# Adjacency pieces taken in pairs through a deeper ring, two kept pieces instead of four, and the first message weight moved behind its aggregation, in a four-stage graph network

**Profile.** How to read it: one execution, slowest core, us unless ns; L and a number is a source line. 1 busy time by engine, 2 the same in 40 slices (tenths; PEclk the granted TensorE clock), 3 DMA queues, 4 the chain that set the end, 5 groups by cost and what they waited for, 6 DMA issues and landing times.

```text
span 1587.0 us, 22832 instructions
## 1 busy us (share of the span) xinstructions
PE 1569.3 (99%) x8007; PEld 1337.8 (84%) x8007; DVE 1363.3 (86%) x1785; ACT 1287.3 (81%) x1616; POOL 132.9 (8%) x117
## 2 busy tenths in 40 slices
PE   7999999999999999999999999999999999999998
PEld 7999987888788887888888888888888888888886
DVE  5477789999999999988998889888898888988986
ACT  7776777788787887888888888888788888888885
POOL 2200130130402303000000000000000000000000
PEclk9999999999999999999999999999999999999999
DMA  9999999999899998988998889998889898989995
GB/s 363 339 324 311 314 320 339 353 342 338 276 312 303 313 309 303 316 304 304 310 314 300 301 300 314 311 312 303 301 295 322 307 308 303 303 299 316 329 324 168
DMA packets 142676, 492.85 MB, mean 311 GB/s; under 512 B 15440, under 2 KB 23632, under 8 KB 142560
## 3 DMA queue, kind: packets, MB, share of 16 engines
q1 hardware_dynamic: 134160, 486.86, 88.9%
q10 hardware_dynamic: 7920, 3.93, 0.8%
q0 software_dynamic: 480, 0.59, 0.1%
HBM read 489.23 MB, written 2.10 MB: 310 GB/s over the span
## 4 chain that ended last, share of the span: by engine, by line
PE 81%; DVE 2%; issue 1%; POOL 0%; DMA 0%; ACT 0%; DVEq 0%
PE ps L946 25%; PE ps L933 25%; PE ps L936 25%; PE ps L1031 2%; DVE lo L653 1%; PE ps L1012 1%; PE ps L1014 1%; PE ps L1013 1%; POOL ring L863 0%; PE ps L996 0%; PE ps L975 0%; PE ps L989 0%; PE ps L982 0%; DVE rows L580 0%; DMA ring<-in_adj_t 0%
## 5 line engine op out<-in xcount | busy, mean ns | idle before, releaser
L653 DVE TENSOR_TENSOR lo<-ring,hi 128x1024 fp32r<-128x1024 f32 x784 | 949.0, 1226 | 122.2 <-ACT hi L417 83.0
L417 ACT ACTIVATE hi<-ring 128x1024 fp32r<-128x1024 f32 x784 | 824.1, 1060 | 205.8 <-PE ps L946 179.4
L933 PE MATMUL ps<-hi,h_lo 128*128 128x512 f32 x1792 | 560.6, 394 | 2.5 <-ACT hi L417 2.5
L946 PE MATMUL ps<-lo,h_hi 128*128 128x512 f32 x1792 | 554.7, 391 | 1.3 <-DVE lo L653 0.7
L936 PE MATMUL ps<-hi,h_hi 128*128 128x512 f32 x1792 | 553.4, 390 | 0.0
L946 PEld LDWEIGHTS ps<-lo,h_hi 128*128 128x128 f32 x1792 | 334.8, 188 | 76.4 <-DVE lo L653 7.5
L936 PEld LDWEIGHTS ps<-hi,h_hi 128*128 128x128 f32 x1792 | 336.7, 188 | 71.0
L933 PEld LDWEIGHTS ps<-hi,h_lo 128*128 128x128 f32 x1792 | 330.3, 188 | 66.1 <-issue 2.8
L902 PE MATMUL ps<-kept,ring 128*128 128x129 f32 x1472 | 181.1, 276 | 8.8 <-ACT kept L362 8.8
L902 PEld LDWEIGHTS ps<-kept,ring 128*128 128x128 f32 x1472 | 178.6, 193 | 8.7 <-issue 8.7
L403 ACT ACTIVATE hi<-ring 128x1024 fp32r<-128x1024 f32 x128 | 135.0, 1055 | 54.3 <-DMA ring<-in_adj 35.8
(11 more groups left out here) (99 smaller groups left out, 752.8 us busy)
## 6 DMA issues: line engine op xcount, KB each, us to landing
ring<-in_adj_t SPq DMA_DIRECT2D x784, 512.0 KB, 5.0
ring<-in_adj SPq DMA_DIRECT2D x128, 512.0 KB, 5.1
kept<-in_adj_t SPq DMA_DIRECT2D x16, 512.0 KB, 6.4
out<-xs ACTq DMA_DIRECT2D x8, 256.0 KB, 5.0
xs<-in_x ACTq DMA_DIRECT2D x7, 256.0 KB, 8.3
xs<-in_x SPq DMA_DIRECT2D x1, 256.0 KB, 3.4
mw<-in_L_gnn_uv_W POOLq DMA_DIRECT2D x3, 64.0 KB, 5.7
h_next<-in_L_gnn_vu_W POOLq DMA_DIRECT2D x2, 64.0 KB, 5.8
```

The lines of the kernel that those rows point to most:

```text
L417: eng.activation(hi[:, k % HI, :], piece_source(k, s, G), ACT.Copy).then_inc(hi_ready, 1)
L653: eng.tensor_tensor(lo[:, k % LO, :], piece_source(k, s, G), hi[:, k % HI, :].bitcast(F32), ALU.subtract).then_inc(lo_ready, 1)
L933: eng.matmul(acc(s % 2, h), b[:, k, :], hi[:, k % HI, h * BANK:(h + 1) * BANK], start=first, stop=False)
L946: op = eng.matmul(acc(s % 2, h), a[:, k, :], lo[:, k % LO, h * BANK:(h + 1) * BANK], start=False, stop=last)
```

**Old kernel.**

| | before |
|---|---|
| time, median of 3 runs | 1589.09 us (1588.25 to 1591.4) |
| profiled execution, own time | 1588.79 us |
| its span | 1587.0 us |
| TensorE (PE) busy | 1569.3 us, 99% |
| VectorE (DVE) busy | 1363.3 us, 86% |
| ScalarE (ACT) busy | 1287.3 us, 81% |
| GpSimd (POOL) busy | 132.9 us, 8% |
| DMA | 492.85 MB, mean 311 GB/s |
| chain of waits, PE | 81% |

**Computes.**

```python
h = relu(layernorm(x)); x = x + (adj.T @ h) / adj.sum(0)[:, None]      # message
h = relu(layernorm(x)); x = x + relu(norm1(adj + I) @ h @ W1)           # conv1
h = relu(layernorm(x)); x = x + relu(norm2(adj + I) @ (h @ W2.T + b2))  # conv2
u = relu(layernorm(x))
for _ in range(3):                    # norm1, norm2: D^-1/2 A D^-1/2, D the row sums
    v = mlp_uv(adj @ u)               # mlp: three layers, leaky ReLU of slope 0.01
    u = mlp_vu(adj @ v)
x = x + v                             # v of the third round; its u is not used
```

**Patch.**

- Pieces go in pairs. One ScalarE instruction makes `hi` of two pieces, one VectorE instruction `lo` of two; TensorE takes the eight products with `hi` of a pair and then the four with `lo`.
- The ring has 10 slots for 7, `hi` and `lo` have 6 for 4. In their room two of every 32 pieces are kept (30 and 31) for four (7, 15, 23, 31).
- In the message stage the column sums of the first 384 columns are taken in two halves, for even and odd pieces, and TensorE adds the halves.
- The second convolution's tail stores its normed rows as they are; the ReLU comes with the split. The turn and the weight are gone there. Pass 3 (`uv_first`) aggregates these rows, and its tail weighs the sums with the first matrix, one product of 512 columns for each half, ahead of the bias.

The core of the diff:

```diff
@@ -20,11 +20,11 @@
 HALVES = KT // TH
 
 
-KEPT = (7, 15, 23, 31)
+KEPT = (30, 31)
 STREAMED = tuple(k for k in range(KT) if k not in KEPT)
-RING = 7
-HI = 4
-LO = 4
+RING = 10
+HI = 6
+LO = 6
 
...
@@ -140,8 +140,9 @@
 
         def piece_sum(s):
 
-            to = cols[:, 1, 0:SPLIT, :] if s == SC - 1 else h_next[:, KT // 2 + (s - 1) * TH:KT // 2 + (s - 1) * TH + SPLIT, :]
-            return to.rearrange("p q f -> p (q f)")
+            if s == SC - 1:
+                return rows[:, :, 0:SPLIT, :].rearrange("p a q f -> p a (q f)")
+            return h_next[:, s * 2 * TH:s * 2 * TH + 2 * SPLIT, :].rearrange("p (a q) f -> p a (q f)", a=2)
 
         x_landed = sems("x_landed", HALVES)
         w_landed = sem("w_landed")
...
@@ -236,8 +239,8 @@
             superchunk(0, 0, 0, tails["start0"])
             rest(0, 0, "message")
             between()
-            for p, kind, end in ((1, "conv1", "message_end"), (2, "conv2", "conv1_end"), (3, "uv", "conv2_end"),
-                                 (4, "vu", "uv_end"), (5, "uv", "vu_end"), (6, "vu", "uv_end"), (7, "last", "vu_end")):
+            for p, kind, end in ((1, "conv1", "message_end"), (2, "conv2", "conv1_end"), (3, "uv_first", "conv2_end"),
+                                 (4, "vu", "uv_first_end"), (5, "uv", "vu_end"), (6, "vu", "uv_end"), (7, "last", "vu_end")):
                 base = p * SC
                 superchunk(base, p, 0, tails[end](base - 1, SC - 1))
                 rest(base, p, kind)
...
@@ -261,11 +264,15 @@
 
             return G - MLP0 * SC
 
-        def piece_source(k, s, G):
+        def pair_source(k, s):
 
             if k in KEPT:
-                return kept[:, bass.ds(s * len(KEPT) + KEPT.index(k), 1), :].rearrange("p a n -> p (a n)")
-            return ring[:, ring_slot(k), :]
+                return kept[:, s * len(KEPT):(s + 1) * len(KEPT), :]
+            return ring[:, ring_slot(k):ring_slot(k) + 2, :]
+
+        def pairs(G, k):
+
+            return ((G - SC) * KT + k) // 2 + 1
 
         def ring_slot(k):
 
...
@@ -311,31 +319,33 @@
                         eng.wait_ge(row_summed, n - RING + 1)
                     eng.dma_start(ring[:, n % RING, :], adj[k * P:(k + 1) * P, s * WIDE:(s + 1) * WIDE])\
                        .then_inc(ring_landed[n % RING], 16)
-                    if s == 0 and k in KEPT:
-                        load_kept(KEPT.index(k))
+                    if n in (2 * RING, 3 * RING):
+                        load_kept(n // RING - 2)
 
             def superchunk(G, p, s, steps):
                 if p == 0:
                     first_pass(s)
                     return
                 for k in range(KT):
-                    if p == 1 and (s * KT + k) % 9 == 4 and len(KEPT) + (s * KT + k) // 9 < SC * len(KEPT):
+                    at = len(KEPT) + (s * KT + k) // 14
+                    if p == 1 and (s * KT + k) % 14 == 11 and at < SC * len(KEPT):
                         eng.wait_ge(pieces_used, FIRST)
-                        load_kept(len(KEPT) + (s * KT + k) // 9)
+                        load_kept(at)
                     if k in KEPT:
                         continue
                     m = STREAMED.index(k)
                     if m >= RING:
-                        eng.wait_ge(lo_ready, (G - SC) * PER + STREAMED[m - RING] + 1)
+                        eng.wait_ge(lo_ready, pairs(G, STREAMED[m - RING]))
                     elif p == 1 and s == 0:
                         eng.wait_ge(pieces_used, FIRST - RING + m + 1)
                         eng.wait_ge(row_summed, FIRST - RING + m + 1)
                     else:
-                        eng.wait_ge(lo_ready, (G - SC - 1) * PER + STREAMED[len(STREAMED) + m - RING] + 1)
+                        eng.wait_ge(lo_ready, pairs(G - 1, STREAMED[len(STREAMED) + m - RING]))
                     eng.dma_start(ring[:, ring_slot(k), :], adj_t[k * P:(k + 1) * P, bass.ds(s * WIDE, WIDE)])\
                        .then_inc(ring_landed[ring_slot(k)], 16)
 
-            no_tails = dict.fromkeys(("message", "message_end", "conv1", "conv1_end", "conv2", "conv2_end", "uv", "uv_end",
+            no_tails = dict.fromkeys(("message", "message_end", "conv1", "conv1_end", "conv2", "conv2_end", "uv_first", "uv_first_end",
+                                      "uv", "uv_end",
                                       "vu", "vu_end", "last"), lambda G, s: {}) | {"start0": {}}
 
...
@@ -400,21 +412,24 @@
                         eng.wait_ge(pieces_used, n - HI + 1)
                     elif n >= HI:
                         eng.wait_ge(row_summed, n - HI + 1)
-                    eng.activation(hi[:, k % HI, :], ring[:, n % RING, :], ACT.Copy,
+                    eng.activation(hi[:, n % HI, :], ring[:, n % RING, :], ACT.Copy,
                                    accum_out=row_part[:, k, s:s + 1]).then_inc(row_summed, 1)
 
                 def bulk(k):
+                    if k % 2:
+                        return
                     n = G * PER + k
-                    if p in (1, 2) and k in diagonal(s):
-
-                        eng.wait_ge(diag_added, diagonal_count(p, k))
-                    elif k not in KEPT:
-                        eng.wait_ge(ring_landed[ring_slot(k)], 16 * ring_count(G, k))
-                    elif p == 1:
-                        eng.wait_ge(kept_landed[s * len(KEPT) + KEPT.index(k)], 16)
-
-                    eng.wait_ge(pieces_used, n - HI + 1)
-                    eng.activation(hi[:, k % HI, :], piece_source(k, s, G), ACT.Copy).then_inc(hi_ready, 1)
+                    for part in (k, k + 1):
+                        if p in (1, 2) and part in diagonal(s):
+
+                            eng.wait_ge(diag_added, diagonal_count(p, part))
+                        elif part not in KEPT:
+                            eng.wait_ge(ring_landed[ring_slot(part)], 16 * ring_count(G, part))
+                        elif p == 1:
+                            eng.wait_ge(kept_landed[s * len(KEPT) + KEPT.index(part)], 16)
+
+                    eng.wait_ge(pieces_used, n - HI + 2)
+                    eng.activation(hi[:, n % HI:n % HI + 2, :], pair_source(k, s), ACT.Copy).then_inc(hi_ready, 1)
                 run(sum_rows if p == 0 else bulk, steps)
 
             def copy_split(h, G, s):
...
@@ -483,10 +503,12 @@
                     op.then_inc(relu_ready[h], 1)
                 return step
 
-            def biased(i, kind):
+            def biased(i, kind, weighed=True):
                 def step(h, G, s):
 
-                    if i == 0:
+                    if not weighed:
+                        eng.wait_ge(first_done[h], mlp_turn(G) + 1)
+                    elif i == 0:
                         eng.wait_ge(pieces_used, (G + 1) * PER)
                     else:
                         eng.wait_ge(lin_done[i - 1][h], mlp_turn(G) + 1)
...
@@ -510,13 +532,15 @@
                 return lambda G, s: slots([(3, 5, biased(0, kind)), (9, 12, biased(1, kind)),
                                            (15, 18, biased(2, kind)), *more], G, s)
 
+            def mlp_first(*more):
+                return lambda G, s: slots([(3, 3, copy_acc), (6, 7, biased(0, 0, weighed=False)), (10, 13, biased(1, 0)),
+                                           (16, 19, biased(2, 0)), *more], G, s)
+
             def conv(d_inv, *more):
-                return lambda G, s: slots([(3, 4, copy_acc), (6, 14, relu_scaled(d_inv)), (15, 24, copy_norm), *more],
-                                          G, s)
+                return lambda G, s: slots([(3, 4, copy_acc), (6, 14, relu_scaled(d_inv)), *more], G, s)
 
             def conv_end(d_inv, *more):
-                return lambda G, s: slots([(3, 4, copy_acc), (6, 12, relu_scaled(d_inv)), (15, 21, copy_norm), *more],
-                                          G, s)
+                return lambda G, s: slots([(3, 4, copy_acc), (6, 12, relu_scaled(d_inv)), *more], G, s)
 
             def split_weights_hi():
 
...
-                "conv1": conv(d_inv1, (19, 28, scale_hw(False))),
-                "conv1_end": conv_end(d_inv1, (19, 25, scale_hw(True)), (20, 26, scaled_hi)),
-                "conv2": conv(d_inv2, (19, 28, store_next(hw_done, conv_turn, conv_next_ready, 1))),
-                "conv2_end": conv_end(d_inv2, (19, 25, tail_hi(hw_done, conv_turn))),
+                "conv1": conv(d_inv1, (15, 24, copy_norm), (19, 28, scale_hw(False))),
+                "conv1_end": conv_end(d_inv1, (15, 21, copy_norm), (19, 25, scale_hw(True)), (20, 26, scaled_hi)),
+                "conv2": conv(d_inv2),
+                "conv2_end": conv_end(d_inv2, (15, 21, relu_hi)),
+                "uv_first": mlp_first((22, 25, mlp_store)), "uv_first_end": mlp_first((22, 25, mlp_hi)),
...
@@ -633,25 +663,30 @@
 
             def superchunk(G, p, s, steps):
                 def add_and_split(k):
+                    if k % 2:
+                        return
                     n = G * PER + k
```

(188 more changed lines are left out.)

**Outcome.** The edit cost 0.93% of the run time.

| | before | after |
|---|---|---|
| time, median | 1589.13 us (1588.25 to 1591.4) | 1604.28 us (1603.5 to 1605.77) |
| ratio, 95% interval | | 1.0093 (1.0081 to 1.0106) |
| span of the profiled execution | 1587.0 us | 1602.5 us |
| PE, DVE, ACT, POOL busy (us) | 1569, 1363, 1287, 133 | 1572, 1304, 1203, 154 |
| DMA | 492.85 MB, 311 GB/s | 517.89 MB, 323 GB/s |

The account below looks back on a forecast made before the run. The prediction took TensorE to set the pace in the adjacency passes. From 1589.1 us it took 3 us for small work and 1 us for buffers, added 1 us of DMA waiting, and gave about 1585.5 us, between 1579 and 1598.

Parts of the forecast that it names:

- Pairing leaves the matmuls as they are, and the other engines' gain is off the path.: Adjacency passes: TensorE's matmuls, about 1.36 us a piece, stay; VectorE and ScalarE save fixed instruction cost but wait on TensorE.
- +1 us for the DMA: Second convolution: allowance of +1 us of waiting, as it would ask about 353 GB/s of the transfers.
- TensorE's own small work shrinks by about 3 us.: TensorE's transposes, weight product, identity instructions and column sums: -3.5, -7.1, +7.3, -1.8 and at most +2 us, together about -3 us.
- The wide product: First message pass: 16 wide weight instructions, estimated at 0.455 us each, +7.3 us, replace 64 instructions worth 7.1 us.
- Six buffers give back about 1 us at the start of the first convolution.: Where message stage meets first convolution, TensorE idles 3.4 of 60 us; six buffers instead of four return about 1 us.
- The transfers are the strongest way to a slower kernel: Transfers hold only about 340 GB/s, second convolution takes some 185 us, total about 1597 us; any slower outcome had chance 0.23.

**Why the prediction was wrong.**

The prediction was 1585.5 us in a range of 1579 to 1598, and the kernel took 1604.3 us. Its sum, 1589.1 - 3 - 1 + 1, comes to 1586.1 us and not to 1585.5 us; beside the miss of 18.8 us that is nothing.

**The main cause.** The kernel is slower because TensorE takes pieces in pairs. With single pieces on all engines, and everything else as changed, it took 1588.7 us; with pairs on ScalarE alone 1590.5 us; with pairs on TensorE alone 1604.5 us; with pairs everywhere 1604.3 us. With TensorE alone in pairs, two things make up the 15.8 us (a tail step is a small product or turn of the superchunk before, woven in behind the piece that its slot names):

- *Its tail steps come one piece later: 9.4 us.* A step of an even slot, as the turn of the sums at slot 2, now stands behind both pieces of its pair. With single pieces and only these steps put one piece back, the kernel took 1598.1 us for 1588.7 us. ScalarE needs the turn for its scaled ReLU, and with six buffers in place of four it comes to that step sooner. So it stands still, 1.95 us for 0.60 us at the step that was looked at, and 31.8 us for 18.8 us in all between 276 and 700 us; the next `hi` is late by as much, and VectorE, which has to carry the norm of the same tail, begins late (it idled 2.63 us for 1.27 us). TensorE's waits grew by 9.2 us, with 6.9 us of its matmuls for `lo` in place of 2.8 us. That VectorE has no lead left when its own work piles up is my reading of the link between the two, not shown by a run. The Trainium skill's page "PSUM — Partial Sum Buffer", section "Engine vs sequencer instructions", calls the queues of ScalarE, VectorE and GpSimd strict FIFO. The trace agrees: behind that stop the ReLU (from 529.76 us, 1.15 us long) and the next `hi` (from 530.78 us) follow back to back.
- *The rest of the pair: 6.4 us.* This is 1604.5 less 1598.1 us: TensorE begins a pair only when both `hi` are there and wants both `lo` after eight products. That was left over, and not run by itself. Buffers that come back in twos cost nothing by themselves: returned in twos with all else single, the kernel took 1588.9 us.

With pairs everywhere, ScalarE's and VectorE's own steps move as well, and the division need not be the same. ScalarE's stop for the turn is 19.4 us there, hardly longer than the 18.8 us with single pieces, so the new stop is not by itself the loss. Two cures of the full change take this stop away: TensorE's first tail step one pair earlier gave 1598.7 us, the steps of ScalarE and VectorE one pair later (with GpSimd's order and TensorE's later steps of the first convolution changed too) 1597.3 us. Neither brings all of it back. The place of the steps thus counts in the full change too, for 5.6 and 7.0 us by these two, and the rest of its loss isn't divided further.

**"Pairing leaves the matmuls as they are, and the other engines' gain is off the path."** This is the step that failed. The matmuls did stay, and the saved busy time of VectorE (59 us) and ScalarE (84 us) did bring nothing; but I treated the pair as a matter of instruction costs only and put its waits at nothing; pairs cost 15.6 us against single pieces. The slot tables count in pieces, and what a slot means changed when an engine began to work in twos. TensorE's waits, beyond the usual distance of its matmuls, grew by 18.6 us, where the sum had +1 us for the DMA and -1 us for the buffers.

**"TensorE's own small work shrinks by about 3 us."** Borne out: about 3.1 us, as the span grew by 15.5 us and the waits by 18.6 us. The wide product was put at 0.455 us and took 0.43 us.

**"Six buffers give back about 1 us at the start of the first convolution."** Not in the changed kernel: between 220 and 280 us TensorE was busy 56.17 us after and 56.64 us before. With single pieces and the same six buffers it was busy 57.80 us there, 1.2 us more than before (its granted clock was 1.00 in this stretch, and 0.97 in both of the others):

```profile
220.00:280.00 60.00, 57.80 (x286) 46.65 (x286) 52.91 (x89) 43.71 (x57) 13.15 (x12) 1.00 0.98 354
```

So about the expected gain was there, and it was gone with the pairs.

**"The transfers are the strongest way to a slower kernel", with about 1597 us.** The direction came true, for another reason. With half of the bytes of passes 1 to 3 left out, the DMA share between 280 and 640 us fell from 0.90 to 0.52 and the kernel took 1604.8 us. The late message passes run at 330 GB/s with as many matmuls as before.

**What stays open.** How the 6.4 us divide between waiting for both `hi`, waiting for both `lo` and the later steps' effect under pairs was not run, nor were pairs on VectorE alone, or on ScalarE and VectorE with TensorE taking single pieces. Single pieces still wait 2.5 us more than the kernel before, which uses up the 3.1 us of saved work; that was not followed up.

**What to carry to other kernels.**

When the piece of work of one engine is made coarser, read its table of woven-in steps again: each step that another engine waits for moves to the end of the coarser piece. When you deepen a buffer, ask too at which steps the producer must wait for the consumer; from those steps on its lead is the distance in the tables, whatever the number of buffers. Busy shares don't show this, and a new wait of the producer doesn't show a loss either: ScalarE's stop for TensorE's turn was 18.8 us in a kernel that lost nothing. Look at the waits of the engine that sets the pace, here TensorE's matmuls for `lo`: 10.1 us in the slower kernel and 2.8 us with single pieces.

**What the runs showed of the hardware.**

GpSimd's root of four columns depends on what VectorE runs beside it: its mean between 280 and 640 us was 2.62 us beside VectorE instructions of 2048 columns and 1.68 us when each of these was given as two of 1024; with single pieces throughout it was 1.78 us. The page "SBUF — State Buffer" of the Trainium skill, section "SBUF: two separate sides", says that VectorE, with two inputs in SBUF, and GpSimd, when it reads SBUF, take a shared pair of ports as an exclusive lock for a whole instruction. These durations agree with that; the lock itself is not seen in them. Here the two instructions together were worth 2.4 us, within the uncertainty of the two ratios.

VectorE's `lo` took 1226 ns for 1024 columns and 2298 ns for 2048, and ScalarE's `hi` 1060 and 1917 ns, so a pair saves 154 ns and 203 ns (busy us, mean ns, idle before; before and then after):

```profile
L653 DVE TENSOR_TENSOR lo<-ring,hi 128x1024 fp32r<-128x1024 f32 x784 | 949.0, 1226 | 122.2 <-ACT hi L417 83.0
L417 ACT ACTIVATE hi<-ring 128x1024 fp32r<-128x1024 f32 x784 | 824.1, 1060 | 205.8 <-PE ps L946 179.4
```

```profile
L688 DVE TENSOR_TENSOR lo<-ring,hi 128x2048 fp32r<-128x2048 f32 x420 | 956.7, 2298 | 179.9 <-ACT hi L432 173.6
L432 ACT ACTIVATE hi<-ring 128x2048 fp32r<-128x2048 f32 x420 | 797.4, 1917 | 118.9 <-PE ps L997 85.5
```

None of this could count in a stretch where TensorE sets the pace.
